# Splitting the row copies over two queues and reordering ScalarE and VectorE in a pipelined three-convolution kernel

## The chip, the cores and the metric

The kernel runs on one core of a Trainium2 chip. Its time is the device time of one execution in microseconds (us); lower is better. The kernel before took 4041.80 us as the median of three runs (4037.97 to 4042.99). The profile shown below is of one execution that took 4042.99 us.

The engines are PE (TensorE, matrix products), DVE (VectorE), ACT (ScalarE), POOL (GpSimd) and SP (SyncE, which here only issues DMAs). SP and ACT each have a DMA queue of their own, written SPq and ACTq. A DMA issue is an instruction in the engine's own sequence: what stands behind it on that engine starts after it.

## The reference

The input x has 64 images of 16 channels of 128 x 128 float32. Four layers follow, each of the form x = x + f(group_norm(x)) with 8 groups:

```
x = x + newton_schulz_inverse(gn(x), 5)        # layer 0: one 128 x 128 matrix per channel
x = x + quantised_conv3x3(gn(x))               # layer 1: x / scale, clip to +-127, round, conv, rescale, bias
x = x + diagonal_conv5(gn(x))                  # layer 2: 5 taps along the diagonal
x = x + circular_conv3x3(gn(x))                # layer 3: written with FFTs, a 3x3 convolution with wrap-around
```

The quantisation scale of layer 1 is a maximum over the whole batch, so layer 0 has to be done for all images before layer 1 begins.

## The kernel before

The program has two stages. The first does layer 0 for all 64 images and stores the result in the HBM scratch x1_scratch. The second, which is all that the change touches, does layers 1 to 3. It takes about the last 1,750 us of the span.

In the second stage an image lies as 128 partitions (8 row phases x 16 channels) by 16 x 128 elements. It is worked on in BPI = 4 chunks of 512 columns, each one PSUM bank; six banks go round. The stage is a software pipeline over STEPS = 67 steps. In step s the engines work on layer 1 of image s, layer 2 of image s - 1 and layer 3 of image s - 3 (PE), while the normalisations for layers 2 and 3 are made for images s and s - 2. There is no planner: each engine runs its own list of instructions in the order in which it is written in the loop over s, and engines meet at semaphores only.

What each engine does in a step, in its order:

- **PE** (L1486 to L1504): conv(1, s), four chunks; conv(3, s-3), four chunks, with the one-column products for the group means and variances between them; diagonals(s-1), four chunks, the layer 2 product (L1466, L1471). diagonals waits for `skewed`, the landing of eight row copies. In conv the last product of a chunk reads the halo tile xh (L1449), and chunk 0 waits for its six halo copies.
- **DVE**: residual(1) with its statistics (L1328, L1338), layer 3's deviations and variance, clamp (L1309), normalise(3) (L1372 to L1381, five one-column instructions), integers (L1314), residual(3) with layer 2's deviations, variance and normalise(2), and last residual(2) with its statistics.
- **ACT**: quotients(s+1) makes T for the quantisation (L1260); root(3) and upper(3) (L1275, L1267, L1270); first(s+1) issues three halo copies of layer 1 and adds a bias (L1184, L1282); root(2); wrap(s-2), four small copies (L1249 to L1254), and three halo copies of layer 3 (L1184); then upper(2, s) (L1267, L1270).
- **POOL**: lower(3), then lower(2) (L1228, four instructions each). lower(2) completes the tile xn of layer 2, and with it the semaphore `normed[2]`.
- **SP**: after `normed[2]` the eight row copies of skew_row (L1176), xk<-xn, one for each row phase, 131.8 KB each; the load of image s + 2 (L1193); three halo copies of layer 1; the store (L1198); three halo copies of layer 3.

Of the names in the rows: T is the scaled input of the quantisation, xn the normalised tiles, F a float32 scratch of upper, xk the skewed copy that diagonals reads, xh the halo tiles, ve, sd, ra, rb, r and nb the one-column steps from a variance to a scale and an offset. A semaphore is written `normed2` in the instruction order where the code has normed[2].

Of the kernel before, what the change touches and what calls it, by code (L numbers as in the profile page):

```python
# [23 lines left out]
RB = 8  # L24
# [6 lines left out]
QMAX = 127.0  # L31
# [10 lines left out]
def conv_net(nc, x, ident, gmat, gsel, w1, w1h, w2, w2h, w3, w3h, scale_w, bias, x1d, out):  # L42
# [43 lines left out]
    with keep:  # L86
# [1023 lines left out]
        with ExitStack() as mem:  # L1110
# [23 lines left out]
            out_stored = [sem(f"out_stored{n}") for n in range(THIRD)]  # L1134
            clamped = sem("clamped")
            quotient = sem("quotient")
# [16 lines left out]
            gchain = [None, None] + [sem(f"gchain{l}") for l in (2, 3)]  # L1153
            CH = 8

# [31 lines left out]
            with nc.Block() as block:  # L1187

                @block.sync
                def _(sp):  # L1190
# [12 lines left out]
                    for s in range(STEPS):  # L1203
                        if there(s - 1):
                            sp.wait_ge(normed[2], s)
                            for r in range(RB):
                                skew_row(sp, r, s - 1)
                        if there(s + 2):
                            load(s + 2)
                        if there(s + 1):  # L1210
                            sp.wait_ge(normed[1], s + 2)
                            halo_copies(sp, 1, s + 1, False)
                        if there(s - 3):
                            store(s - 3)
                        if there(s - 2):
                            sp.wait_ge(wrapped, 2 * (s - 1))
                            halo_copies(sp, 3, s - 2, False)
# [25 lines left out]
                def _(act):  # L1243
# [41 lines left out]
                    quotients(0)  # L1285
                    first(0)
                    for s in range(STEPS):
                        if there(s + 1):
                            quotients(s + 1)
# [5 lines left out]
                        if there(s):  # L1295
                            root(2, s)
                        if there(s - 2):
                            wrap(s - 2)
                            act.wait_ge(wrapped, 2 * (s - 1))
                            halo_copies(act, 3, s - 2, True)  # L1300
                        if there(s):
                            upper(2, s)

                @block.vector
                def _(dve):
                    def clamp(n):

                        dve.wait_ge(quotient, n + 1)
                        nc.vector.tensor_scalar(T[:, :, :], T[:, :, :], QMAX, MAGIC, ALU.min, ALU.add).then_inc(clamped, 1)  # L1309

                    def integers(n):

                        dve.wait_ge(clamped, n + 1)
                        nc.vector.tensor_scalar(padded(xn[1][n % 2], 0)[:, 1:NJ + 1, L:L + H], T[:, :, :], MAGIC, -QMAX,  # L1314
# [52 lines left out]
                    def normalise(l, n):  # L1367
# [5 lines left out]
                        link.wait()  # L1373
                        link.done(nc.vector.tensor_scalar(c["rb"][:, :], c["ra"][:, :], c["ra"][:, 0:1], c["ve"][:, 0:1],
                                                          ALU.mult, ALU.mult))
                        link.wait()
                        link.done(nc.vector.tensor_scalar(c["rb"][:, :], c["rb"][:, :], -0.5 * XUP, 1.5 * XUP, ALU.mult, ALU.add))
                        link.wait()
                        link.done(nc.vector.tensor_scalar(c["r"][:, :], c["ra"][:, :], c["rb"][:, 0:1], None, ALU.mult))
                        link.wait()  # L1380
                        nc.vector.tensor_scalar(c["nb"][:, :], c["r"][:, :], c["m"][:, 0:1], -1.0, ALU.mult,  # L1381
                                                ALU.mult).then_inc(scale_set[l], 1)

                    clamp(0)
                    integers(0)
                    for s in range(STEPS):
# [10 lines left out]
                        if there(s + 1):  # L1397
                            clamp(s + 1)
                        if there(s - 2):
                            normalise(3, s - 2)  # L1400
                        if there(s + 1):
                            integers(s + 1)
                        for u in range(BPI):
# [162 lines left out]
```

## Time and profile before

| | |
|---|---|
| median of three runs | 4041.80 us |
| the profiled execution | 4042.99 us |
| its span | 4041.2 us |
| PE busy | 3882.1 us, 96% of the span |
| DVE busy | 3161.3 us, 78% |
| ACT busy | 2458.9 us, 61% |
| POOL busy | 2416.6 us, 60% |

The page counts only computing instructions as busy. An engine that issues a DMA or waits for a semaphore is idle in it. The rows further below come from four views: the list of waits (who waited for whom, total, times, longest), the timeline (start, duration, engine, line, what was written from what, how many in a row, and in brackets the idle time just before and what ended it), the chain that ended last (start, duration, what), and the page itself.

### The profile page before, as it was taken

The page shows a single profiled execution, that of the slowest core. Times are in us where ns is not written, and L with a number is a line of the kernel's source. Part 1 is how long each engine was busy: PE and PEld are TensorE (multiplying, and loading weights), DVE is VectorE, ACT ScalarE, POOL GpSimd, SP SyncE. Part 2 cuts the span into 40 slices and gives each one's busy share as a digit, 9 for nine tenths or more (in the row PEclk, how much of TensorE's full clock was granted, in tenths as well). Part 3 has the DMA queues.
Part 4 walks back from the last instruction along what each step waited for, and adds up shares of the span by engine and source line. Part 5 has one row for each costly group of instructions (what it writes and reads, how often), then busy time and mean ns, then how long its engine had stood idle before and what let it go on. Part 6 is the DMA issues. An engine that isn't in the chain of part 4 may idle for free. (4 is left out here: it accounts for less than half of the span.)

```text
span 4041.2 us, 91064 instructions
## 1 busy us (share of the span) xinstructions
PE 3882.1 (96%) x35017; PEld 2994.3 (74%) x35017; DVE 3161.3 (78%) x7205; ACT 2458.9 (61%) x4490; POOL 2416.6 (60%) x3154
## 2 busy tenths in 40 slices
PE   7999999999999999999999589999999999999998
PEld 7999999999999999999999344444444444444443
DVE  5888888888888888888888667777777777777774
ACT  5776677777777777777777345455455455555552
POOL 6888888888888888888888323333332332332332
PEclk9999999999999999999999799999999999999999
DMA  2122211222122222221221368777777777778774
GB/s 71 56 63 64 64 59 59 64 64 59 58 64 64 64 64 64 64 64 56 61 64 43 75 133 175 174 165 162 164 168 175 169 160 163 169 171 175 162 159 106
DMA packets 339918, 422.11 MB, mean 104 GB/s; under 512 B 25312, under 2 KB 288160, under 8 KB 323104
## 3 DMA queue, kind: packets, MB, share of 16 engines
q1 hardware_dynamic: 324128, 377.40, 39.1%
q10 hardware_dynamic: 15360, 38.88, 3.7%
q8 instruction: 282, 4.62, 0.5%
q14 instruction: 148, 1.21, 0.1%
HBM read 135.18 MB, written 134.22 MB: 67 GB/s over the span
## 5 line engine op out<-in xcount | busy, mean ns | idle before, releaser
L1228 POOL TENSOR_TENSOR xn<-F,xn 128x512 f16<-128x512 f32 x512 | 543.4, 1093 | 1189.6 <-ACT xn L1270 1189.6
L1444 PE MATMUL bank<-xn,wt 128*128 128x512 f16 (+1 forms) x3072 | 765.0, 384 | 15.3 <-DVE xn L1314 11.8
L484 ACT ACTIVATE P<-bank 128x512 f32<-128x512 f32 x1024 | 606.6, 608 | 267.6 <-PE bank L1007 155.4
L1466 PE MATMUL bank<-xk,wt 128*32 128x512 f16 x6144 | 634.9, 386 | 43.3 <-DMA xk<-xn 42.9
L1328 DVE SCALAR_TENSOR_TENSOR x<-bank,wu,x 128x512 f32<-128x512 f32 x512 | 377.4, 747 | 299.7 <-PE bank L1471 269.9
L1444 PEld LDWEIGHTS bank<-xn,wt 128*128 128x128 f16 (+1 forms) x3072 | 296.0, 102 | 361.8 <-issue 40.1
L1267 ACT ACTIVATE F<-x,nb,r 128x2048 f32<-128x2048 f32 x128 | 268.1, 2095 | 346.6 <-issue 218.6
L1471 PE MATMUL bank<-xk,wth 128*32 128x512 f16 x3072 | 469.2, 381 | 0.0
L1466 PEld LDWEIGHTS bank<-xk,wt 128*32 128x32 f16 x6144 | 295.6, 95 | 204.9 <-DMA xk<-xn 47.6
L334 POOL TENSOR_TENSOR W<-W 128x512 f16<-128x512 f32 x256 | 289.5, 1160 | 145.1 <-ACT W L517 145.1
L1338 DVE BATCH_NORM_STATS2 bs<-x 128x6 f32<-128x512 f32 x512 | 355.5, 694 | 17.6
L597 DVE BATCH_NORM_STATS2 st<-X 128x6 f32<-128x256 f32 x1024 | 351.5, 409 | 5.8 <-DMA X<-in_x 5.7
L526 ACT ACTIVATE W<-X,nb,r 128x256 f32<-128x256 f32 x512 | 258.7, 587 | 133.8 <-POOL nb L362 130.4
L379 POOL TENSOR_TENSOR S<-P 128x512 f32<-128x512 f32 x256 | 317.8, 1278 | 33.5 <-ACT P L484 33.4
L390 POOL TENSOR_TENSOR P<-P,idt 128x512 f32<-128x512 f32 x256 | 318.3, 1272 | 31.4 <-ACT P L484 31.4
L374 POOL TENSOR_TENSOR YX<-idt,YX 128x512 f32<-128x512 f32 x256 | 323.7, 1275 | 5.5 <-ACT YX L474 5.5
L385 POOL TENSOR_TENSOR S<-S,P 128x512 f32<-128x512 f32 x256 | 318.5, 1277 | 0.0
L1449 PE MATMUL bank<-xh,wth 96*128 96x512 f16 (+1 forms) x1024 | 307.7, 381 | 7.4 <-DMA xh<-xn 7.4
L1471 PEld LDWEIGHTS bank<-xk,wth 128*32 128x32 f16 x3072 | 165.3, 96 | 171.2 <-issue 3.2
L474 ACT ACTIVATE YX<-bank,cs 128x128 f32<-128x128 f32 x1024 | 277.8, 382 | 11.3 <-PE bank L939 2.7
L701 DVE SCALAR_TENSOR_TENSOR X<-bank,cout,X 128x128 f32<-128x128 f32 x1024 | 270.5, 343 | 13.0 <-PE bank L1033 13.0
L635 DVE TENSOR_TENSOR P<-bank,idt 128x512 f32<-128x512 f32 x256 | 176.9, 691 | 109.1 <-PE bank L1024 103.4
(144 smaller groups left out, 8369.3 us busy)
## 6 DMA issues: line engine op xcount, KB each, us to landing
xk<-xn SPq DMA_DIRECT2D x512, 131.8 KB, 4.4
X<-in_x SPq DMA_DIRECT2D x64, 1024.0 KB, 4.8
x_scratch<-X SPq DMA_DIRECT2D x64, 1024.0 KB, 5.8
X<-x_scratch SPq DMA_DIRECT2D x64, 1024.0 KB, 8.6
out<-x SPq DMA_DIRECT2D x64, 1024.0 KB, 6.8
xh<-xn SPq DMA_DIRECT2D x192, 131.8 KB, 4.6
xh<-xn ACTq DMA_DIRECT2D x192, 131.8 KB, 5.5
xh<-xn SPq DMA_DIRECT2D x192, 65.9 KB, 5.2
```

Of the source, the lines that this page charges most:

```text
L374: nc.gpsimd.tensor_tensor(e, eyes, e, ALU.subtract).then_inc(a_new, 1)
L379: nc.gpsimd.tensor_tensor(quad(S, q), quad(P1, q), quad(P2, q), ALU.add).then_inc(s_new, 1)
L385: nc.gpsimd.tensor_tensor(quad(S, q), quad(S, q), quad(P3, q), ALU.add).then_inc(q_new, 1)
L390: nc.gpsimd.tensor_tensor(quad(P2, q), quad(P2, q), eyes, ALU.add).then_inc(r_new, 1)
L484: nc.scalar.activation(into[:, 4 * q:4 * q + 4, :], banks[q][:, :].rearrange("p (m w) -> p m w", m=4), ACT.Copy).then_inc(sb, 1)
L597: ins = nc.vector.bn_stats((st0, st1)[k][:, g, :], group_of(X[slot], g))
L1228: ins = nc.gpsimd.tensor_tensor(padded(xn[l][n % 2], 1)[:, a + 1:a + 5, L:L + H], F[l][:, a:a + 4, :], padded(xn[l][n % 2], 0)[:, a + 1:a ...
L1328: nc.vector.scalar_tensor_tensor(out=dst, in0=bank, scalar=col[:, 0:1], in1=xs_of(l, n)[:, at, :], op0=ALU.mult, op1=ALU.add).then_inc(eva ...
L1338: nc.vector.bn_stats(bst_[l][:, u, :], xs_of(l, n)[:, 4 * u:4 * u + 4, :]).then_inc(gchain[l], 1)
L1444: nc.tensor.matmul(bank, wt[l][:, a, k, :], v, start=(k == a == b == 0), stop=False)
L1466: nc.tensor.matmul(bank[32 * q:32 * q + 32, :], wt[2][:, a, e, 32 * q:32 * q + 32], rows(b, 2 * q + e, 0), start=(a == b == e == 0), stop= ...
L1471: ins = nc.tensor.matmul(bank[32 * q:32 * q + 32, :], wth[2][:, a, e, 32 * q:32 * q + 32], rows(b, 2 * q + e, back), start=False, stop=(a ...
```

## The change

It has five parts, all in the second stage.

1. The eight row copies xk<-xn of an image were all issued by SP. Now SP issues those of rows 0, 2, 4 and 6, and ACT those of rows 1, 3, 5 and 7. ACT does it at the start of its step, behind a wait for `normed[2]`, and ahead of quotients(s+1).
2. On ACT upper(2, s) moves up: it stands behind root(2, s) and ahead of wrap(s-2) and the layer 3 halo copies, where it stood behind them.
3. On DVE clamp and integers become one function, quantise, and stand together ahead of normalise(3). integers stood behind normalise(3).
4. In normalise two tensor_scalar instructions with scalars read from a tile become three tensor_tensor instructions; the count of the chain semaphore goes from 8 to 9.
5. The semaphore between clamp and integers has a new name.

```diff
@@ -1132,7 +1132,7 @@
             scaled_f = [None, None] + [sem(f"scaled_f{l}") for l in (2, 3)]
             high = [None, None] + [sem(f"high{l}") for l in (2, 3)]
             out_stored = [sem(f"out_stored{n}") for n in range(THIRD)]
-            clamped = sem("clamped")
+            q_chain = sem("q_chain")
             quotient = sem("quotient")
             scale_set = [None, None] + [sem(f"scale_set{l}") for l in (2, 3)]
             biased = sem("biased")
@@ -1151,7 +1151,7 @@
             gvar_sb = [None, None] + [sem(f"gvar_sb{l}") for l in (2, 3)]
             groot = [None, None] + [sem(f"groot{l}") for l in (2, 3)]
             gchain = [None, None] + [sem(f"gchain{l}") for l in (2, 3)]
-            CH = 8
+            CH = 9
 
 
             LATE = (None, 0, 1, 3)
@@ -1203,7 +1203,7 @@
                     for s in range(STEPS):
                         if there(s - 1):
                             sp.wait_ge(normed[2], s)
-                            for r in range(RB):
+                            for r in range(0, RB, 2):
                                 skew_row(sp, r, s - 1)
                         if there(s + 2):
                             load(s + 2)
@@ -1284,7 +1284,12 @@
 
                     quotients(0)
                     first(0)
+                    act.wait_ge(xk_zeroed, 2)
                     for s in range(STEPS):
+                        if there(s - 1):
+                            act.wait_ge(normed[2], s)
+                            for r in range(1, RB, 2):
+                                skew_row(act, r, s - 1)
                         if there(s + 1):
                             quotients(s + 1)
                         if there(s - 2):
@@ -1294,23 +1299,20 @@
                             first(s + 1)
                         if there(s):
                             root(2, s)
+                            upper(2, s)
                         if there(s - 2):
                             wrap(s - 2)
                             act.wait_ge(wrapped, 2 * (s - 1))
                             halo_copies(act, 3, s - 2, True)
-                        if there(s):
-                            upper(2, s)
 
                 @block.vector
                 def _(dve):
-                    def clamp(n):
+                    def quantise(n):
 
                         dve.wait_ge(quotient, n + 1)
-                        nc.vector.tensor_scalar(T[:, :, :], T[:, :, :], QMAX, MAGIC, ALU.min, ALU.add).then_inc(clamped, 1)
-
-                    def integers(n):
-
-                        dve.wait_ge(clamped, n + 1)
+                        link = Link(dve, q_chain, n)
+                        link.done(nc.vector.tensor_scalar(T[:, :, :], T[:, :, :], QMAX, MAGIC, ALU.min, ALU.add))
+                        link.wait()
                         nc.vector.tensor_scalar(padded(xn[1][n % 2], 0)[:, 1:NJ + 1, L:L + H], T[:, :, :], MAGIC, -QMAX,
                                                 ALU.subtract, ALU.max).then_inc(normed[1], 1)
 
@@ -1371,18 +1373,18 @@
                         dve.wait_ge(groot[l], n + 1)
                         link.done(nc.vector.reciprocal(c["ra"][:, :], c["sd"][:, :]))
                         link.wait()
-                        link.done(nc.vector.tensor_scalar(c["rb"][:, :], c["ra"][:, :], c["ra"][:, 0:1], c["ve"][:, 0:1],
-                                                          ALU.mult, ALU.mult))
+                        link.done(nc.vector.tensor_tensor(c["rb"][:, :], c["ra"][:, :], c["ra"][:, :], ALU.mult))
+                        link.wait()
+                        link.done(nc.vector.tensor_tensor(c["rb"][:, :], c["rb"][:, :], c["ve"][:, :], ALU.mult))
                         link.wait()
                         link.done(nc.vector.tensor_scalar(c["rb"][:, :], c["rb"][:, :], -0.5 * XUP, 1.5 * XUP, ALU.mult, ALU.add))
                         link.wait()
-                        link.done(nc.vector.tensor_scalar(c["r"][:, :], c["ra"][:, :], c["rb"][:, 0:1], None, ALU.mult))
+                        link.done(nc.vector.tensor_tensor(c["r"][:, :], c["ra"][:, :], c["rb"][:, :], ALU.mult))
                         link.wait()
                         nc.vector.tensor_scalar(c["nb"][:, :], c["r"][:, :], c["m"][:, 0:1], -1.0, ALU.mult,
                                                 ALU.mult).then_inc(scale_set[l], 1)
 
-                    clamp(0)
-                    integers(0)
+                    quantise(0)
                     for s in range(STEPS):
                         for u in range(BPI):
                             if u == BPI - 1 and there(s - 2):
@@ -1395,11 +1397,9 @@
                         if there(s - 2):
                             variance(3, s - 2)
                         if there(s + 1):
-                            clamp(s + 1)
+                            quantise(s + 1)
                         if there(s - 2):
                             normalise(3, s - 2)
-                        if there(s + 1):
-                            integers(s + 1)
                         for u in range(BPI):
                             if there(s - 3):
                                 residual(3, s - 3, u)
```

ACT in the steady part of the second stage, one step; xn_0 and xn_1 are the two buffers, and an operation with `waits normed2,scale_set2` is upper(2). Before:

```order
L1275 ACTIVATE sd<-ve 128x1 [waits gvar_sb2]
L1249 ACTIVATE xn_1<-xn_1 128x2x16 [waits normed3]
L1251 ACTIVATE xn_1<-xn_1 128x2x16
L1253 ACTIVATE xn_1<-xn_1 128x2x132 [waits wrap_chain]
L1254 ACTIVATE xn_1<-xn_1 128x2x132
L1184 DMA xh_1<-xn_1 16x2x2108 [waits wrapped]
L1184 DMA xh_1<-xn_1 16x2x2108 x2
L1267 ACTIVATE F<-x_1,nb,r 128x2048 [waits normed2,scale_set2]
L1270 ACTIVATE xn_1<-F 128x16x128 [waits scaled_f2]
L1260 ACTIVATE T<-X,ncol,acol 128x2048 [waits normed1,x1_in1]
L1275 ACTIVATE sd<-ve 128x1 [waits gvar_sb3]
```

And now, the same place:

```order
L1275 ACTIVATE sd<-ve 128x1 [waits gvar_sb2]
L1267 ACTIVATE F<-x_0,nb,r 128x2048 [waits normed2,scale_set2]
L1270 ACTIVATE xn_0<-F 128x16x128 [waits scaled_f2]
L1249 ACTIVATE xn_0<-xn_0 128x2x16 [waits normed3]
L1251 ACTIVATE xn_0<-xn_0 128x2x16
L1253 ACTIVATE xn_0<-xn_0 128x2x132 [waits wrap_chain]
L1254 ACTIVATE xn_0<-xn_0 128x2x132
L1184 DMA xh_0<-xn_0 16x2x2108 [waits wrapped]
L1184 DMA xh_0<-xn_0 16x2x2108 x2
L1176 DMA xk<-xn_0 16x2x2108 [waits normed2]
L1176 DMA xk<-xn_0 16x2x2108 x3
L1260 ACTIVATE T<-X,ncol,acol 128x2048 [waits normed1,x1_in0]
```

The two instructions of upper(2) went ahead of the wrap and its copies, and between the halo copies and T there are now four DMA issues, the first of which waits for normed2.

DVE in the same stretch, around the quantisation; ve with gvar3 is layer 3's variance, and x with conv_ps3 its residual. Before:

```order
L1364 TENSOR_SCALAR ve<-bank 128x1 [waits gvar3]
L1309 TENSOR_SCALAR T<-T 128x2048 [waits quotient]
L1372 RECIPROCAL ra<-sd 128x1 [waits groot3]
L1374 TENSOR_SCALAR rb<-ra,ve 128x1 [waits gchain3]
L1377 TENSOR_SCALAR rb<-rb 128x1 [waits gchain3]
L1379 TENSOR_SCALAR r<-ra,rb 128x1 [waits gchain3]
L1381 TENSOR_SCALAR nb<-r,m 128x1 [waits gchain3]
L1314 TENSOR_SCALAR xn_0<-T 128x16x128 [waits clamped]
L1328 SCALAR_TENSOR_TENSOR x_1<-bank,wu,x_1 128x512 [waits conv_ps3]
```

And now (the line numbers are those of the changed file):

```order
L1366 TENSOR_SCALAR ve<-bank 128x1 [waits gvar3]
L1314 TENSOR_SCALAR T<-T 128x2048 [waits quotient]
L1316 TENSOR_SCALAR xn_0<-T 128x16x128 [waits q_chain]
L1374 RECIPROCAL ra<-sd 128x1 [waits groot3]
L1376 TENSOR_TENSOR rb<-ra 128x1 [waits gchain3]
L1378 TENSOR_TENSOR rb<-rb,ve 128x1 [waits gchain3]
L1380 TENSOR_SCALAR rb<-rb 128x1 [waits gchain3]
L1382 TENSOR_TENSOR r<-ra,rb 128x1 [waits gchain3]
L1384 TENSOR_SCALAR nb<-r,m 128x1 [waits gchain3]
L1330 SCALAR_TENSOR_TENSOR x_1<-bank,wu,x_1 128x512 [waits conv_ps3]
```

The write of the quantised xn went ahead of the five (now six) one-column instructions, at whose end ACT's upper(3) waits for nb. The orders of PE and POOL are the same in both kernels.

## Rows read from the trace of the kernel before

**Rows 1.** The page, section 2: granted TensorE clock in 40 slices, tenths.
```profile
PEclk9999999999999999999999799999999999999999
```

**Rows 2.** Waits from 2380 to 3965 us: total us, times, longest us.
```profile
ACT F L1267 <- issue: 211.2, 60, 5.0
...
PE bank L1466 <- DMA xk<-xn: 32.8, 40, 1.6
```

**Rows 3.** Timeline of PE, starts of four diagonals: start, us, what, [idle before].
```profile
2380.45 0.62 PE L1466 MATMUL bank<-xk,wt 128*32 128x512 f16 x8 [1.47 <-DMA xk<-xn]
...
2485.77 0.40 PE L1466 MATMUL bank<-xk,wt 128*32 128x512 f16 x4 [0.94 <-DMA xk<-xn]
...
2511.51 0.62 PE L1466 MATMUL bank<-xk,wt 128*32 128x512 f16 x8
...
3965.45 0.62 PE L1466 MATMUL bank<-xk,wt 128*32 128x512 f16 x8 [0.43 <-DMA xk<-xn]
```

**Rows 4.** Timeline of PE in one step: its start, and its first layer 3 halo product.
```profile
3023.97 0.83 PE L1444 MATMUL bank<-xn,wt 128*128 128x512 bf16 x3
...
3029.60 0.81 PE L1449 MATMUL bank<-xh,wth 96*128 96x512 f16 x3
```

**Rows 5.** Timeline of SP, the eight row copies of that step.
```profile
3029.64 5.38 SPq L1176 DMA_DIRECT2D xk<-xn  x8
```

**Rows 6.** Timeline of ACT in that step, and upper(2) of the step before.
```profile
3021.27 2.10 ACT L1267 ACTIVATE F<-x,nb,r 128x2048 f32<-128x2048 f32 x1 [3.49 <-issue]
...
3034.52 2.09 ACT L1267 ACTIVATE F<-x,nb,r 128x2048 f32<-128x2048 f32 x1 [2.00 <-DVE nb L1381]
...
3036.65 1.85 ACTq L1184 DMA_DIRECT2D xh<-xn  x3
3038.55 2.01 ACT L1282 ACTIVATE X<-X,bst 128x2048 f32<-128x2048 f32 x1
...
3042.90 0.35 ACT L1249 ACTIVATE xn<-xn 128x32 f16<-128x32 f16 x1 [2.25 <-POOL xn L1228]
...
3044.20 3.41 ACTq L1184 DMA_DIRECT2D xh<-xn  x3
3047.71 2.09 ACT L1267 ACTIVATE F<-x,nb,r 128x2048 f32<-128x2048 f32 x1 [3.54 <-issue]
...
3051.65 2.08 ACT L1260 ACTIVATE T<-X,ncol,acol 128x2048 f32<-128x2048 f32 x1
```

**Rows 7.** Timeline of DVE in that step.
```profile
3032.20 1.22 DVE L1309 TENSOR_SCALAR T<-T 128x2048 f32<-128x2048 f32 x1
3033.33 0.15 DVE L1372 RECIPROCAL ra<-sd 128x1 f32<-128x1 f32 x1
...
3034.27 0.21 DVE L1381 TENSOR_SCALAR nb<-r,m 128x1 f32<-128x1 f32 x1
...
3040.68 0.16 DVE L1372 RECIPROCAL ra<-sd 128x1 f32<-128x1 f32 x1 [0.62 <-ACT sd L1275]
...
3041.63 0.21 DVE L1381 TENSOR_SCALAR nb<-r,m 128x1 f32<-128x1 f32 x1
```

**Rows 8.** Timeline of DVE at the stage's start: quantisation back to back, a small chain.
```profile
2295.93 1.22 DVE L1309 TENSOR_SCALAR T<-T 128x2048 f32<-128x2048 f32 x1
2297.19 1.23 DVE L1314 TENSOR_SCALAR xn<-T 128x2048 bf16<-128x2048 f32 x1
...
2298.59 0.17 DVE L1354 TENSOR_TENSOR dv<-dv 128x8 f32<-128x8 f32 x1
2298.79 0.17 DVE L1356 SCALAR_TENSOR_TENSOR dv<-bs,dv 128x8 f32<-128x8 f32 x1
```

**Rows 9.** The chain that ended last, the last image's halo copies on ACT.
```profile
4017.82 0.60 ACTq L1184
...
4019.66 5.15 DMA xh<-xn
```

**Rows 10.** All instructions of line L1184: time from issue to landing.
```profile
DMA to landing us min/median/max: 2.3/5.4/7.1
```

## The prediction, written before the changed kernel ran

> **What bounds the kernel now.** I read the page first. The clock row [rows 1] shows full speed in the second stage but for its first slice, so nothing is to be won from the clock there. Then the length of a step: PE starts the diagonals of the first steady step at 2380.45 us and of the last at 3965.45 us [rows 3], and between them ACT's upper(2) waited 60 times, once a step [rows 2]. So a step takes (3965.45 - 2380.45) / 60 = 26.42 us. The same view has a step in which PE did not wait for its row copies: 2485.77 to 2511.51, 25.74 us [rows 3]. That is PE's own work, and the floor of every version in which PE's list is not changed. The reader is to see that PE, at 96% busy, still has 26.42 - 25.74 = 0.68 us of slack a step, 41 us in 60 steps, and that the list of waits gives 32.8 us of it to the copies xk<-xn, in 40 steps, 1.6 us at most [rows 2]. The change can't win more than about 41 us plus a little at the start of the stage.
>
> The chain behind that wait is long. upper(2) starts on ACT at 3021.27, SP issues the first row copy at 3029.64 (8.37 us later, with upper, POOL's lower(2) and its semaphore between), and needs 5.38 us for eight, 0.67 each [rows 5, 6]. Ahead of upper(2) ACT holds the wrap and three halo copies: 3042.90 to 3047.71, 4.81 us, of which 3.51 are DMA issues [rows 6]. These issues are the "issue" wait of 211.2 us in the list [rows 2]. Two queues are thus near their limit at once, PE's and this chain, and a third, ACT's own list, comes close to them after the change.
>
> **The change part by part.** All offsets are from B, the start of PE's step (3023.97 [rows 4]).
>
> Part 3, integers ahead of normalise(3). clamp starts at B + 8.23 (3032.20) and ra 1.13 us later [rows 7]. Now integers stands between and depends on clamp: back to back the two start 1.26 us apart [rows 8], and ra follows integers after the same 1.13 us (an instruction of the same size). From ra to nb it is 0.94 us today [rows 7]. Part 4 makes that six instructions in place of five: five steps of 0.20 us, the spacing of the small tensor_tensor [rows 8], 1.00 us, so 0.06 us more in each of two chains. Bounds: nothing, if tensor_tensor is so much quicker than the scalar form, and 0.20, if it saves nothing. nb to upper(3) is 0.25 us (3034.27 to 3034.52 [rows 6, 7]). upper(3) then starts at 8.23 + 1.26 + 1.13 + 1.00 + 0.25 = B + 11.87, where it starts at B + 10.55 now: 1.32 us later. By itself this lengthens the way to the third layer.
>
> Part 2, upper(2) ahead of the wrap. From upper(3) to the bias it is 4.03 us, from the bias over root(2) to DVE's ra 2.13, to nb 1.00, to upper(2) 0.25 [rows 6, 7, 8]. upper(2) starts at 11.87 + 7.41 = B + 19.28, and its row copies can be issued 8.37 us on, at B + 27.65. With a step of 25.74 that is 1.91 us into the next step; today it is 3029.64 - 3023.97 = 5.67 us into it. So the copies start 3.8 us sooner, more than twice the longest wait of 1.6 us. The wait of the diagonals on xk goes, and would go without part 1. DVE's residual(2) starts 1.4 us later in a step, behind nb; six banks stand between PE and it, so I cost it at nothing.
>
> Part 1, four copies on ACT. The wait for normed2 that is added stands in front of quotients(s+1), root(3) and upper(3), and DVE's clamp, and all that is behind it on DVE, waits for the T that quotients makes. The wait itself costs nothing: normed2 comes 8.37 us after upper(2) starts, and ACT comes to it after 3.94 + 1.30 + 3.51 = 8.75 us (upper, wrap, halo issues [rows 6]). The cover is only 0.38 us. The four issues behind it do cost. Go once round ACT's list, from one upper(3) to the next:
>
> 4.03 + 2.13 + 1.00 + 0.25 (to upper(2)) + 3.94 + 1.30 + 3.51 (upper(2), wrap, halo issues) = 16.16 us; then the four issues, K; then T to clamp 2.08 + 0.04, clamp to integers 1.26, integers to ra 1.13, ra to nb 1.00, nb to upper(3) 0.25 = 5.76 us. Together 21.92 + K. In this loop each step waits for the one before it, and it fits under PE's 25.74 only if K is at most 3.8 us.
>
> K has no row of its own. The least is four issues at SP's undisturbed 0.67 us [rows 5] and 0.1 us to the next instruction, 2.8 us. But SP issues its four at the same time. The nearest row for that is the layer 3 halo copies, of the same size and released on SP and ACT by the same semaphore: ACT's three take 3.41 us and 3.51 to the next instruction [rows 6], where three alone would take 2.0. Taken as ACT's own pace that gives K = 4/3 x 3.51 = 4.68, the upper end. Taken as a shared pace it is six issues in 3.41, 0.57 each: eight take 4.55, less the 0.38 us by which SP starts ahead, plus 0.10, K = 4.27. I take this one, because it is the same situation with one more issue on each side. ACT's loop is then 26.19 us.
>
> The Trainium skill says the contrary of a shared pace: issuing DMAs on several engines at once "will only save the time on the sequencer it takes to initiate the DMA" (DMA: Bandwidth & Descriptors, "Issuing engines are not separate DMA queues"), and balancing over the issuing engines "may help" where issue is the bottleneck (Trace Analysis, "DMA Optimizations"). By that rule K is 2.8 us, ACT's loop 24.7, and the step PE's. The 3.41 us [rows 6] speak against it.
>
> A second limit: the halo copies of layer 3 now come after upper(2). Their first issue is at 19.28 + 3.94 + 1.30 = B + 24.52, the last lands (4019.66 + 5.15) - 4017.82 = 6.99 us after that [rows 9], at B + 31.51. PE reads them in the next step, 5.63 us in [rows 4], and has 25.74 - 5.63 = 20.11 us left from there. Two steps need 31.51 + 20.11 = 51.62, so 25.81 a step: PE's floor, almost. With the longest landing of line L1184, 7.1 us after the last issue [rows 10], it would be 1.95 us more in two steps, 26.79.
>
> Start and end: the first steady step loses its wait of 1.47 us [rows 3]; before it and in the drain, PE waits for the chain of one image, where copies on ACT are neither behind nor ahead of anything long, and I take nothing. Parts 5 and SP's shorter list cost nothing: the load of the image two ahead waits for residual(1) in any case.
>
> Sum: 60 x (26.42 - 26.19) + 1.5 = 15.3 us less. The profiled execution took 4042.99 us, 1.2 above the median 4041.80. So 4027.7 on its scale, and 4026.5 on that of the median; I say 4026.
>
> **The rivals.**
>
> PE alone sets the step (chance 0.22). K is 3.8 or less, since the two queues do not disturb each other, and the step is 25.81. Gain 60 x 0.61 + 1.5 = 38 us: 4004. For it: three layer 1 halo copies on ACT take only 1.85 us [rows 6]; against it: they are half as large, and the layer 3 ones, with SP issuing beside, take 3.41.
>
> ACT's queue becomes the bound and costs more than the wait did (0.21). Place: between the halo copies of layer 3 and quotients, seven issues in a row with SP issuing too. K = 4.68 gives a step of 26.60, 60 x 0.18 - 1.5 = 9 us more: 4051. It decides from K = 4.50, where the loop is 26.42; each further 0.1 us costs 6 us. For it: ACT's pace of 1.17 us an issue; against it: with the queues sharing, SP is served first and ends sooner.
>
> The wait moves from xk to xh (0.14). The halo copies go out beside eight row copies, and land 1.2 us later than in rows 9: 52.8 / 2 = 26.4 a step, no gain: 4040. For it: landings reach 7.1 us [rows 10]; against it: the row copies are issued behind them.
>
> **How the numbers follow.** The forecast has 0.40; 0.03 is left for anything else. What a measurement of this kernel can tell is about 0.2%, 8 us. My forecast lies 7 us beyond that bound, so a good part of its own spread (K of 4.39 and more) falls into no change. Faster: the 0.22 of PE alone and most of the forecast, together 0.59. Within 0.2%: the rival of xh and the rest of the forecast, 0.19. Slower by over 0.2%, which needs K above 4.65 or a late xh: 0.22. Range: PE alone, 4004, at the low end; at the high end K = 4.68 and a little for a late landing beside it, 4054.
>
> **What the profile after will show.** Right: PE's wait for xk gone from the list; diagonals' starts 26.1 to 26.3 us apart; on ACT, behind the layer 3 halo copies, four issues xk<-xn in about 4.3 us, then T at once; DVE's T waiting for ACT, which it never does now; small PE waits at the halo product L1449. If ACT's four issues take under 3.8 us and DVE never waits for T, PE alone sets the step. If they take over 4.6 us, it is slower. I am wrong in the mechanism if the xk wait is still there, or if ACT waits for POOL ahead of its row copies: then the 0.38 us of cover was not there.

## The result: 3.6% slower, and the profile after

The changed kernel takes 4185.67 us, median of four runs (4181.94 to 4189.95); the kernel before, on the same chip, 4039.89. The ratio is 1.0361, 95% interval 1.0342 to 1.0379. The forecast was 4026 us, a gain, in a range of 4004 to 4054. It was wrong in sign and by 160 us.

The waits of the changed kernel in its steady part (total us, times, longest us), as in [rows 2]; PEld is PE's weight load:

```profile
ACT T L1260 <- issue: 516.6, 59, 9.8
ACT F L1267 <- DVE nb L1384: 367.2, 119, 3.6
PEld bank L1449 <- DMA xh<-xn: 172.6, 60, 5.3
...
PE bank L1449 <- DMA xh<-xn: 142.7, 59, 4.8
...
DVE T L1314 <- ACT T L1260: 32.4, 44, 1.6
```

The wait for the row copies xk is gone, all 32.8 us of it. In its place PE waits 142.7 us for the halo copies xh, in 59 of 60 steps, up to 4.8 us. ACT stands 516.6 us ahead of T, which is DMA issues; it was 211.2 us ahead of upper(2). Of the page:

```profile
span 4187.4 us, 91192 instructions
PE 3941.0 (94%) x35017; PEld 3015.9 (72%) x35017; DVE 3239.6 (77%) x7333; ACT 2454.5 (59%) x4490; POOL 2416.7 (58%) x3154
PEclk9999999999999999999998899999999999999998
xk<-xn SPq DMA_DIRECT2D x256, 131.8 KB, 6.4
xk<-xn ACTq DMA_DIRECT2D x256, 131.8 KB, 6.2
```

PE is busy 59 us longer with the same 35017 products, so some of them ran slower; why stands further down. The step, worked out as in the prediction from the first and last diagonals of the 60 steady steps (2380.18 and 4108.39 us), is 28.80 us in place of 26.42: 143 us in 60 steps, the whole loss. It is uneven, 25.7 us at the least and 33.0 at the most.

One step of ACT in the changed kernel, from upper(3) to the next upper(3):

```profile
3009.45 2.09 ACT L1267 ACTIVATE F<-x,nb,r 128x2048 f32<-128x2048 f32 x1 [3.55 <-DVE nb L1384]
...
3018.48 2.09 ACT L1267 ACTIVATE F<-x,nb,r 128x2048 f32<-128x2048 f32 x1 [2.90 <-DVE nb L1384]
...
3022.42 0.33 ACT L1249 ACTIVATE xn<-xn 128x32 f16<-128x32 f16 x1
...
3023.70 3.45 ACTq L1184 DMA_DIRECT2D xh<-xn  x3
3027.49 4.76 ACTq L1176 DMA_DIRECT2D xk<-xn  x4
3032.36 2.09 ACT L1260 ACTIVATE T<-X,ncol,acol 128x2048 f32<-128x2048 f32 x1 [8.69 <-issue]
3035.70 0.20 ACT L1275 ACTIVATE sd<-ve 128x1 f32<-128x1 f32 x1 [1.24 <-DVE ve L1366]
3039.18 2.10 ACT L1267 ACTIVATE F<-x,nb,r 128x2048 f32<-128x2048 f32 x1 [3.28 <-DVE nb L1384]
```

The four row copies take 4.87 us to the next instruction, where 4.27 were taken in the sum; the median over the 60 steady steps is 5.19, the longest 6.37. And from upper(3) to upper(2) it is 9.03 us, where the sum had 7.41. The missing 1.62 us are on DVE, in the chain that makes nb:

```profile
3015.61 0.16 DVE L1374 RECIPROCAL ra<-sd 128x1 f32<-128x1 f32 x1 [2.00 <-ACT sd L1275]
3015.81 0.95 DVE L1376 TENSOR_TENSOR rb<-ra 128x1 f32<-128x1 f32 x1
3016.80 1.01 DVE L1378 TENSOR_TENSOR rb<-rb,ve 128x1 f32<-128x1 f32 x1
3017.85 0.15 DVE L1380 TENSOR_SCALAR rb<-rb 128x1 f32<-128x1 f32 x1
3018.04 0.16 DVE L1382 TENSOR_TENSOR r<-ra,rb 128x1 f32<-128x1 f32 x1
```

Two instructions on one column take 0.95 and 1.01 us; the third of the same kind takes 0.16. POOL in that stretch:

```profile
3013.57 4.23 POOL L1228 TENSOR_TENSOR xn<-F,xn 128x512 f16<-128x512 f32 x4 [15.31 <-ACT xn L1270]
```

The four subtractions end at 3017.80, and the second slow instruction at 3017.81. Counted over the trace: 62 of the 128 rb<-ra started while POOL was at work, mean 0.80 us; the other 66 took 0.16. Of rb<-rb,ve it is 52 with 1.01 us and 76 with 0.16. The scalar forms of the kernel before took 0.27 us in either case. A DVE instruction with two tensors in SBUF waits here for the POOL instruction under way. The Trainium skill states it (SBUF — State Buffer, "SBUF: two separate sides"): a DVE instruction with two SBUF inputs and a GpSimd instruction that reads SBUF share a pair of ports, and whichever starts first holds it for its whole length. The trace agrees, 0.16 against 1.01 us.

PE at the halo product in the step that followed:

```profile
3033.79 1.46 PE L1449 MATMUL bank<-xh,wth 96*128 96x512 f16 x3 [4.74 <-DMA xh<-xn]
3035.04 0.43 PE L1483 MATMUL bank<-q,gm 128*128 128x1 f32 x2
3035.33 4.00 PE L1444 MATMUL bank<-xn,wt 128*128 128x512 f16 x9
3039.12 1.18 PE L1449 MATMUL bank<-xh,wth 96*128 96x512 f16 x3
...
3042.25 0.81 PE L1449 MATMUL bank<-xh,wth 96*128 96x512 f16 x3
3042.90 2.13 PE L1444 MATMUL bank<-xn,wt 128*128 128x512 f16 x9
```

PE waited 4.74 us, and the nine products behind it took 4.00 us where nine take 2.13 later in the step. The granted clock was 1.00 from 3029 to 3033 us, while PE waited; it fell to its lower level, 1.2 GHz, at 3033.04, shortly before the wait ended, and came back at 3039.87. In the 60 steady steps it fell 28 times, each time during or within 1.4 us after a wait of 2.7 to 4.8 us, and the 59 us by which PE is busy longer are some 2.1 us for each fall. Over 1540 us of steady steps the clock was 0.96 in the changed kernel and 1.00 before. The step of that wait was 33.04 us long (diagonals at 3012.69 and 3045.73), 7.31 above the floor of 25.73, and only 4.74 of them are the wait: the slower products cost some 2.5 us more in this step. The chain of waits names what PE waited for:

```profile
3023.70 0.64 ACTq L1184
3024.38 1.18 ACTq L1184
3025.59 8.16 DMA xh<-xn
```

The last halo copy lands 8.16 us after its issue; in [rows 9] it was 5.15. Over the steady steps the median is 6.6 us, the longest 8.2; in those of the kernel before it was 5.75, the longest 7.0.

### The profile page after: what moved, and what is told of

Same layout as the page of the kernel before. It is cut to its first block and busy times, and to the rows that moved or that the text cites. A ratio compares the mean times of both kernels' runs of the same rounds, so it can differ in the third digit from the quotient of the medians.

```text
span 4187.4 us, 91192 instructions
## 1 busy us (share of the span) xinstructions
PE 3941.0 (94%) x35017; PEld 3015.9 (72%) x35017; DVE 3239.6 (77%) x7333; ACT 2454.5 (59%) x4490; POOL 2416.7 (58%) x3154
## 5 line engine op out<-in xcount | busy, mean ns | idle before, releaser
L1444 PE MATMUL bank<-xn,wt 128*128 128x512 f16 (+1 forms) x3072 | 813.6, 403 | 15.3 <-DVE xn L1316 11.8
L1444 PEld LDWEIGHTS bank<-xn,wt 128*128 128x128 f16 (+1 forms) x3072 | 308.7, 106 | 391.9 <-issue 93.9
L1449 PE MATMUL bank<-xh,wth 96*128 96x512 f16 (+1 forms) x1024 | 325.2, 401 | 153.1 <-DMA xh<-xn 153.0
L1260 ACT ACTIVATE T<-X,ncol,acol 128x2048 f32<-128x2048 f32 x64 | 134.0, 2093 | 548.4 <-issue 542.8
L1449 PEld LDWEIGHTS bank<-xh,wth 96*128 96x128 f16 (+1 forms) x1024 | 98.5, 101 | 308.6 <-DMA xh<-xn 187.0
## 6 DMA issues: line engine op xcount, KB each, us to landing
xk<-xn SPq DMA_DIRECT2D x256, 131.8 KB, 6.4
xk<-xn ACTq DMA_DIRECT2D x256, 131.8 KB, 6.2
xh<-xn SPq DMA_DIRECT2D x192, 131.8 KB, 4.4
xh<-xn ACTq DMA_DIRECT2D x192, 131.8 KB, 5.3
```

The source lines that it names most:

```text
L1444: nc.tensor.matmul(bank, wt[l][:, a, k, :], v, start=(k == a == b == 0), stop=False)
L1449: ins = nc.tensor.matmul(bank, wth[l][:, a, :], v, start=False, stop=(a, b) == products[-1])
```

## The experiments

Twelve more kernels were run. The step of each was worked out like the two above, from PE's diagonals. "Parts" are those of the change; all but before and before_sp_issues_halo3 also have part 5, the new name of the semaphore.

| kernel | parts | median us | ratio, 95% interval | step us |
|---|---|---|---|---|
| before | none | 4040 to 4045 | 1 | 26.42 |
| changed | 1 2 3 4 | 4185.67 | 1.0361 (1.0342 to 1.0379) | 28.80 |
| no1_all_but_part1 | 2 3 4 | 4153.31 | 1.0274 (1.0258 to 1.0289) | 28.33 |
| no2_all_but_part2 | 1 3 4 | 4362.58 | 1.0785 (1.0769 to 1.0801) | 31.70 |
| no3_all_but_part3 | 1 2 4 | 4108.18 | 1.0156 (1.0141 to 1.0171) | 27.53 |
| no4_all_but_part4 | 1 2 3 | 4090.95 | 1.0118 (1.0101 to 1.0135) | 27.19 |
| hold_rows_for_halo | 2 3 4 | 4077.31 | 1.0091 (1.0074 to 1.0108) | 26.98 |
| only1_split | 1 | 4282.40 | 1.0599 (1.0583 to 1.0615) | 30.40 |
| only2_upper_early | 2 | 4012.35 | 0.9932 (0.9917 to 0.9946) | 26.01 |
| only4_tensor_tensor | 4 | 4042.68 | 1.0001 (0.9992 to 1.0011) | 26.41 |
| only12_split_and_early | 1 2 | 4017.68 | 0.9941 (0.9926 to 0.9956) | 26.01 |
| only23_early_and_integers | 2 3 | 4071.69 | 1.0066 (1.0047 to 1.0086) | 27.00 |
| only24_early_and_tensor | 2 4 | 4092.15 | 1.0117 (1.0094 to 1.0140) | 27.17 |
| before_sp_issues_halo3 | none | 4000.28 | 0.9900 (0.9886 to 0.9915) | 25.73 |

Two theories stood at the start. Q: ACT's own list is the bound. H: the layer 3 halo copies are late, and land slowly since row copies follow them.

### One part undone at a time

**no1_all_but_part1**

```diff
-                            for r in range(0, RB, 2):
+                            for r in range(RB):
                                 skew_row(sp, r, s - 1)
...
-                        if there(s - 1):
-                            act.wait_ge(normed[2], s)
-                            for r in range(1, RB, 2):
-                                skew_row(act, r, s - 1)
```

> The changed kernel with part 1 undone: SP issues all eight row copies again, parts 2 to 4 stay. Theory Q (ACT's own list is the bound: four issues of 1.27 us each on ACT, 5.1 us, and two one-column tensor_tensor instructions that stand for up to 1 us beside POOL): ACT's round falls from 28.4 to 23.3 us, the step becomes PE's 25.8, time about 4005 us, faster than the kernel before by 0.9%. Theory H (the layer 3 halo copies are late and land slowly since eight row copies are issued right behind them, whoever issues them; PE waits at the halo product and its clock falls): the row copies still stand behind the halo copies, so the landing stays near 8 us, PE still waits 2 to 4 us in every second step, time 4120 to 4185 us.

Measured 4153.31 us: H's range, far from Q's 4005. With no row copy on ACT at all, PE still waited 120.1 us for xh, and the last halo copy landed as late as in the changed kernel:

```profile
3016.19 8.12 DMA xh<-xn
```

So part 1, on which the prediction had staked the sum, makes 32 of the 146 us lost when the other parts are there. The other 108 to 114 are in parts 2 to 4 together.

**no4_all_but_part4**

```diff
...
-                        link.done(nc.vector.tensor_tensor(c["rb"][:, :], c["ra"][:, :], c["ra"][:, :], ALU.mult))
-                        link.wait()
-                        link.done(nc.vector.tensor_tensor(c["rb"][:, :], c["rb"][:, :], c["ve"][:, :], ALU.mult))
+                        link.done(nc.vector.tensor_scalar(c["rb"][:, :], c["ra"][:, :], c["ra"][:, 0:1], c["ve"][:, 0:1],
+                                                          ALU.mult, ALU.mult))
...
-                        link.done(nc.vector.tensor_tensor(c["r"][:, :], c["ra"][:, :], c["rb"][:, :], ALU.mult))
+                        link.done(nc.vector.tensor_scalar(c["r"][:, :], c["ra"][:, :], c["rb"][:, 0:1], None, ALU.mult))
```

> The changed kernel with part 4 undone: the scalar forms again in normalise, five instructions, parts 1 to 3 stay. The slow tensor_tensor rows (mean 0.48 and 0.52 us where the quick ones take 0.16) cost 1.35 us a step on ACT's round. Theory Q: 28.4 - 1.35 = 27.0 us a step, about 4080 us. Theory H: the halo copies go out 1.35 us sooner, worth half of that a step (two steps in its loop), and a little of the clock: about 28 us a step, 4130 to 4145 us. A third theory, that the slow instructions are hidden: no difference from 4186.

Measured 4090.95: 95 us better, more than the 1.35 us a step of the slow rows (81 us) and near Q's 4080. H alone had 4130 or more. Both loops pass through this chain, so both get shorter by it, and PE waits less for xh (82.9 us in place of 142.7); its clock fell 12 times in place of 28.

**no3_all_but_part3**

```diff
...
                             quantise(s + 1)
                         if there(s - 2):
                             normalise(3, s - 2)
+                        if there(s + 1):
+                            integers(s + 1)
```

> The changed kernel with part 3 undone: integers behind normalise(3) again; parts 1, 2 and 4 stay. upper(3) starts 1.3 us sooner after T. Theory Q: ACT's round 27.1 us, about 4085 us. Theory H: half of 1.3 us a step, 28.3 us, about 4150 us. If the order on DVE doesn't matter: 4186.

Measured 4108.18, between the two (4085 and 4150), 77 us better than the changed kernel. The 1.3 us by which part 3 delays upper(3) are paid almost in full, 1.27 us a step.

**no2_all_but_part2**

```diff
                             root(2, s)
-                            upper(2, s)
                         if there(s - 2):
                             wrap(s - 2)
                             act.wait_ge(wrapped, 2 * (s - 1))
                             halo_copies(act, 3, s - 2, True)
+                        if there(s):
+                            upper(2, s)
```

> The changed kernel with part 2 undone: upper(2) behind the wrap and the halo copies again, so on ACT it stands directly ahead of the wait for normed2 and the four row copies; parts 1, 3 and 4 stay. Both theories: ACT now waits for POOL's four subtractions (about 4.3 us) in front of the row copies, with nothing to do. By ACT's list: the halo issues now come ahead of upper(2), which also waits for POOL's lower(3) at the wrap; round 32 us a step, 4380 to 4420 us. If ACT's list is not the bound, the halo copies are early again and the time falls below that of the changed kernel (under 4185).

Measured 4362.58, 17 us under the range: ACT's list sets the step when upper(2) stands directly ahead of the wait for POOL. DVE's T waited 261.2 us for ACT there, PE not at all for xh. Both loops show in runs, and which one binds depends on the order.

### Is it the copies behind that slow the halo copies?

**hold_rows_for_halo**, the kernel of no1 with one more wait:

```diff
                             sp.wait_ge(normed[2], s)
+                            if there(s - 3):
+                                sp.wait_ge(halo[3][(s - 3) % 2], 16 * 6 * ((s - 3) // 2 + 1))
                             for r in range(RB):
                                 skew_row(sp, r, s - 1)
```

> The changed kernel with part 1 undone (as no1_all_but_part1, 4153 us), and SP waits until the six layer 3 halo copies have landed before it issues the row copies. Nothing else differs. Theory H: the last halo copy lands in 5.2 us again in place of 8.1, the halo loop is (25.9 + 1.9 + 5.2 + 20.1) / 2 = 26.5 us a step, PE's clock falls less often, the row copies land some 16 us into the step where they are needed after 15.4, so a small wait for xk comes back: 4050 to 4070 us. Rival, that the halo copies are slow for another reason (two queues issuing at once, or the queue itself): landing stays 8 us, and the time stays at 4150 or rises.

Measured 4077.31 against 4153.31: a wait added makes the kernel 76 us faster. The chain of waits of this kernel:

```profile
3042.35 5.33 DMA xh<-xn
3047.74 0.59 SPq L1176
```

The last halo copy lands in 5.33 us again. Over the steps in which PE waited for it, the time from the last issue on ACT to PE's product has a median of 5.2 us here, 6.8 in no1, 6.7 in the changed kernel (8.2 to 8.4 at the most), and the clock stays at 1.00. It ends 7 us above the expected range; the row copies, issued 12.3 us after the start of upper(2) in place of 8.4 (medians), are waited for again, 48.1 us in all. That the copies behind are the cause is shown by their delay alone. The other kernels agree: the median landing of the last halo copy is 6.6 to 6.7 us in all eight whose row copies follow at once, with part 1 or without, and 5.1 to 5.8 in the five where none follow. What makes it 5.75 in the kernel before and 5.1 here was not tested. Where in the DMA engines the two sets meet was not tested, nor why the landing is 6.7 us in most steps and 8.1 in some.

### One part at a time, on the kernel before

**only2_upper_early**: only the diff of part 2 (the reverse of that of no2).

> The kernel before with part 2 alone: upper(2) ahead of the wrap and the layer 3 halo copies. Theory H (the halo copies now come after upper(2), and the last of them, with the row copies issued right behind, lands 8.1 us after its issue instead of 5.2): halo copies first issued 23.2 us into the step, last landed at 33.2, PE's rest 20.1, so 53.3 for two steps, 26.6 us a step, and something for the clock that falls after PE's wait: 4050 to 4090 us, PE waiting for xh and no longer for xk. Rival, as the prediction had it: with the landing of 5.2 the step is PE's 25.8, 4005 us.

Measured 4012.35, a gain of 0.7%. H's 4050 to 4090 missed, since it took 8.1 us for the landing where the median is 6.8: (23.2 + 1.9 + 6.8 + 20.1) / 2 = 26.0 us, and 26.01 was measured. PE waits for xh already, but by little, 25.0 us, and its weight loads twice as long:

```profile
PEld bank L1448 <- DMA xh<-xn: 50.3, 52, 3.0
```

Part 2 is thus the useful part, and it uses up all the room that the halo copies had.

**only4_tensor_tensor**: only the tensor_tensor forms.

> The kernel before with part 4 alone: tensor_tensor forms in normalise. In the old order normalise(2) runs while POOL does lower(3), so I expect the two-tensor instructions of layer 2 slow there as well (0.8 to 1.0 us where they take 0.16 beside an idle POOL), and those of layer 3 quick. But upper(2) does not wait for nb there (it stands behind the wrap and the copies), so it costs nothing on the path: 4042 us within 8. Rival: the slow pair holds DVE back, residual(2) late, 0.5 us or more a step: 4070 us.

Measured 4042.68, ratio 1.0001. The slow instructions are all there (62 rb<-ra beside a busy POOL, mean 0.86 us):

```profile
L1376 DVE TENSOR_TENSOR rb<-rb,ve 128x1 f32<-128x1 f32 x118 | 67.4, 571 | 4.1
L1374 DVE TENSOR_TENSOR rb<-ra 128x1 f32<-128x1 f32 x118 | 60.0, 508 | 4.1
```

In the old order upper(2) stands behind the wrap, which waits for POOL anyway, so nb is early enough. The same edit costs nothing here and 95 us in the changed kernel.

**only1_split**: only the diff of part 1.

> The kernel before with part 1 alone. ACT then goes from upper(2) straight to the wait for POOL's lower(2), 8.37 us after upper(2) starts, then 5.1 us of issues, then T. Round: 13.2 from upper(3) to upper(2) (with the wait for lower(3) ahead of the wrap), 8.4, 5.1, 4.4: 31.1 us a step, 4310 to 4340 us. If ACT's list has slack that I do not see: near 4040.

Measured 4282.40, 28 us under the range: the four issues took 4.33 us here, where the last issue on ACT lies 10 us back. ACT has nothing between upper(2) and the wait:

```profile
3000.28 1.91 ACT L1270 ACTIVATE xn<-F 128x2048 f16<-128x2048 f32 x1
3006.53 4.33 ACTq L1176 DMA_DIRECT2D xk<-xn  x4
3010.97 2.09 ACT L1260 ACTIVATE T<-X,ncol,acol 128x2048 f32<-128x2048 f32 x1 [8.77 <-issue]
```

### Two parts together

**only12_split_and_early**: parts 1 and 2.

> The kernel before with parts 1 and 2. Theory (three loops; the slowest sets the step): ACT's round is 15.6 us from upper(3) to behind the halo copies, 5.1 for four row copies, and 4.4 us back to upper(3) without integers in between: 25.7, at PE's floor. The halo loop is that of part 2 alone, (10.55 + 12.6 + 1.9 + 6.8 + 20.1) / 2 = 26.0 us a step. So part 1 costs nothing on top of part 2: 4012 to 4025 us. Rival, that part 1 costs its issue time whatever stands beside it (it took 1.0 us a step and more in the changed kernel): 4050 us or more.

Measured 4017.68, inside the range, a step of 26.01 as with part 2 alone. Part 1 costs 241 us alone and nothing measurable on top of part 2: the row copies take 5.15 us on ACT, and its round without integers and the slow chain just fits.

**only23_early_and_integers**: parts 2 and 3.

> The kernel before with parts 2 and 3. The halo copies go out 1.3 us later in the step than with part 2 alone, and two steps share it: (11.85 + 12.6 + 1.9 + 6.8 + 20.1) / 2 = 26.6 us, and 0.1 to 0.3 us for PE's clock, which falls after longer waits: 4050 to 4070 us. If the halo copies are not what PE waits for, part 3 adds nothing to the 4012 us of part 2.

Measured 4071.69, 59 us more than part 2 alone, a little over the range. The step grew by 0.99 us; half of part 3's 1.3 us is 0.65. Of the 0.34 left, some 0.17 are slower products, since PE is busy 10 us longer than with part 2 alone (3892.8 against 3882.7) and its clock fell 12 times in place of 3; this is read and not isolated, and the rest stays open.

**only24_early_and_tensor**: parts 2 and 4.

> The kernel before with parts 2 and 4. Part 4 alone was neutral (4043) though its two instructions were as slow there, since upper(2) stood behind the wrap. Now upper(2) waits for nb, and the halo copies stand behind upper(2): 1.4 to 1.5 us later. (10.6 + 14.1 + 1.9 + 6.8 + 20.1) / 2 = 26.75 us, and 0.1 to 0.3 for the clock: 4055 to 4080 us. If the stall is hidden here too: 4012.

Measured 4092.15, 12 us over the range, 80 us more than part 2 alone. The neutral edit of only4 costs 1.16 us a step as soon as upper(2) waits for nb.

### A version that is faster than both

**before_sp_issues_halo3**: none of the parts; SP issues all six halo copies of layer 3.

```diff
                         if there(s - 2):
                             sp.wait_ge(wrapped, 2 * (s - 1))
+                            halo_copies(sp, 3, s - 2, True)
                             halo_copies(sp, 3, s - 2, False)
...
                             wrap(s - 2)
-                            act.wait_ge(wrapped, 2 * (s - 1))
-                            halo_copies(act, 3, s - 2, True)
```

> The kernel before, but SP issues all six layer 3 halo copies (ACT's three moved to SP). ACT then goes from the wrap straight to upper(2), 3.5 us sooner; POOL and the row copies follow 3.5 us sooner, which is more than PE's longest wait for them (1.6 us). The halo copies are not later by more than 1 us, and the row copies are issued some 5 us after the last of them, so they should not be slowed. Theory (issue time on ACT is what made the old chain long; landing is only slow when copies follow closely): the step is PE's 25.8, 4005 to 4012 us, faster than before by 0.8%. Rival: SP's list of 22 issues becomes the bound, or the halo wait takes over: 4040 or more.

Measured 4000.28 us, 1.0% faster than the kernel before, and 4.4% than the changed one (4000.28 / 4185.67). ACT and SP:

```profile
3024.45 0.35 ACT L1250 ACTIVATE xn<-xn 128x32 f16<-128x32 f16 x1 [2.10 <-POOL xn L1229]
...
3025.63 2.08 ACT L1268 ACTIVATE F<-x,nb,r 128x2048 f32<-128x2048 f32 x1
3027.74 1.91 ACT L1271 ACTIVATE xn<-F 128x2048 f16<-128x2048 f32 x1
```

```profile
3025.75 5.17 SPq L1184 DMA_DIRECT2D xh<-xn  x6
3033.99 5.34 SPq L1176 DMA_DIRECT2D xk<-xn  x8
```

upper(2) follows the wrap with no issue between. The halo copies are all issued 3.1 us before the first row copy, and the last lands 4.3 us after its issue (median); the row copies still start 3.6 us sooner after the wrap than before (9.54 in place of 13.2). PE waits for neither (the list of waits names no DMA at all), and the diagonals start 25.73 or 25.74 us apart in every steady step:

```profile
2943.49 0.62 PE L1465 MATMUL bank<-xk,wt 128*32 128x512 f16 x8
...
2969.23 0.62 PE L1465 MATMUL bank<-xk,wt 128*32 128x512 f16 x8
```

## Why the prediction was wrong, step by step

**What bounds the kernel now: right.** PE's floor of 25.74 us a step was read from one step, and the last experiment ran at 25.73 for 60 steps and 4000 us, where the prediction's lower end was 4004. The waits, that for xk above all, were what stood between.

**Part 2, the row copies sooner and the wait for xk gone: right** in all eight kernels that have part 2 without the added wait. The 3.8 us were 2.7 in the changed kernel: the row copies start 13.6 us after PE's diagonals (median), where it was 16.3, since part 4's slow chain stands ahead of upper(2).

**Part 1, K = 4.27 us: mis-sized.** K was 5.19 at the median of the changed kernel. The shared pace itself was near: in only1_split and no2_all_but_part2, where no copy was issued just before, the eight issues take 4.29 us, 0.54 each, and K is 4.38. But in the new order they stand right behind the halo copies, and there every issue is slower. ACT's four are the row at 3027.49 further up; these are SP's four beside them, and all eight on SP alone in the same place of no1_all_but_part1:

```profile
3026.85 4.58 SPq L1176 DMA_DIRECT2D xk<-xn  x4
...
3046.42 6.64 SPq L1176 DMA_DIRECT2D xk<-xn  x8
```

From 3026.85 to 3032.25 it is 5.40 us for eight, 5.35 on the median, against 6.6 on SP alone there, and 5.4 on SP alone with nothing just ahead (as in [rows 5], and again in hold_rows_for_halo). The split thus saves 1.1 to 1.3 us of the issue time of eight, and holds ACT for 5.2 us in return. The rule of the Trainium skill that was weighed there (DMA: Bandwidth & Descriptors, "Issuing engines are not separate DMA queues"), that issuing on several engines saves time on the sequencer, is borne out in kind. The K of 2.8 us that the prediction drew from it is not: on ACT an issue takes 1.2 to 1.4 us (medians) beside SP's, and not the 0.67 of [rows 5]. By itself the miss was worth 0.92 us a step. ACT's loop is then 27.1 us, and some 40 us are lost in place of the forecast's gain; no4_all_but_part4, which has parts 1 to 3, ran at 27.19. The prediction's own sign of a slower kernel, four issues in over 4.6 us, did appear, but it stood for a small part of the loss.

**Part 4, 0.06 us with bounds of 0 and 0.20: the step that failed most plainly.** It was 1.68 us in the step shown (2.62 from ra to nb in place of 0.94), and the slow instructions cost 1.35 a step on the mean. I had read the quick instance of a two-tensor instruction [rows 8]. The whole line of the same trace gives this:

```profile
L1354 DVE TENSOR_TENSOR dv<-dv x128: 166/167/798, 2298.6 to 4004.0; 128x8 f32<-128x8 f32 x128
```

Its longest is 0.80 us, and its 25 instances that began while POOL was at work have a mean of 0.37; the line after it in [rows 8], L1356, reached 1.02. And in the step of [rows 7] POOL was at work over the whole of layer 2's chain, from ra at 3040.68 to nb at 3041.63:

```profile
3038.64 4.23 POOL L1228 TENSOR_TENSOR xn<-F,xn 128x512 f16<-128x512 f32 x4 [9.02 <-ACT xn L1270]
```

I bounded a duration by one row where the line's own maximum was five times it, and did not ask what POOL does at the time. Part 2 then put the chain on the path.

**The second limit, halo copies at 25.81 us: right mechanism, mis-sized landing.** 6.99 us from first issue to last landing was read from the drain [rows 9], where nothing is issued behind them. In the new order row copies follow at once, and it is 8.5 to 8.6 us on the median and up to 10. Half of the miss could have been read before: over the steady steps of the kernel before the same time has a median of 7.75 us, at most 8.8. With the 1.35 us of part 4 the halo loop alone is (11.87 + 14.0 + 8.6 + 20.1) / 2 = 27.3 us, and 28.33 was measured without part 1. The prediction had this as the fourth case, at 0.14, and priced it at 4040; it named "for it" the long landings [rows 10], and "against it" that the row copies are issued behind, which was the very cause.

**Left out: the clock.** The prediction took the clock as settled because the row of before showed it full [rows 1]. But PE's waits there were 1.6 us at most [rows 2]. With waits of 2.7 to 4.8 us it fell 28 times, some 2.1 us each. Without part 1 PE is busy 52 us longer than before (3934.5 us), 0.9 us a step, which is most of the 1.0 us between 27.3 and 28.33. That is read from the profiles and was not isolated by a run.

**The sum.** Three loops lay within 0.5 us of each other (PE 25.74, halo 25.81, ACT 26.19), and each term was a little or much too small. ACT's round is 26.19 + 0.92 for K + 1.35 for part 4 = 28.5; the halo loop with the clock is 28.2; 28.80 was measured with both. Undoing 1, 3 or 4 gives back 0.5, 1.3 and 1.6 us, 3.4 together, where undoing all three (part 2 alone, 26.01) gives 2.8. So the costs do not add up; that the loops and the falls of the clock are shared is the likely reason, and not isolated.

## What to carry to other kernels

When a chain is shortened by reordering, write down every loop of the new order and the room between the nearest two; where they lie within a few per cent, the forecast is only as good as the smallest term, and edits that were neutral begin to cost. Read a duration as the minimum, median and maximum of its line, with what the neighbouring engines do at the slow ones. A copy that somebody waits for should not have a batch of others issued right behind it: move its issue to the queue that is idle, and leave a gap.

## What the runs showed of the hardware that I had not expected

- Two queues that issue 131.8 KB copies together are only a little faster than one. Eight take 4.3 us split and 5.4 on SP alone where no copy was issued just before, and 5.35 and 6.6 right behind six halo copies (medians of 60 steps). A single issue on ACT takes 1.2 to 1.4 us beside SP's, where SP alone has 0.63 to 0.68.
- A copy lands later through copies issued after it, on another queue too. The last halo copy on ACT lands 5.1 to 5.8 us after its issue (medians of five kernels) with no row copy behind it, and 6.6 to 6.7 us (eight kernels; up to 8.3) with eight right behind it. Delaying those eight alone brought 6.7 down to 5.1.
- A one-column DVE instruction with two tensors from SBUF takes 0.16 us beside an idle POOL and 0.8 to 1.0 us (means) beside a busy one; the form with scalars read from a tile takes 0.27 us in both cases.
- PE's granted clock fell to its lower level during or within 1.4 us after single waits of 2.7 to 4.8 us, which came about every second step.
